# Macaron block on one core: all probabilities turned through DRAM, their diagonals loaded from there, the last job in halves

### What is the reference?

```python
# x: (8, 256, 128) f32; k0 (256, 512), k1 (512, 512), k2 (512, 128) booleans; s0, s1, s2 scalars
def ffn(x):
    h = concatenate([x, -x], axis=-1)
    h = relu(s0 * (h @ where(k0, 1., -1.))) * 2
    h = relu(s1 * (h @ where(k1, 1., -1.))) * 2
    return s2 * (h @ where(k2, 1., -1.))
def attn(x):
    q, k, v = split(x @ W_qkv + b_qkv, 3, axis=-1)
    A = softmax(where(tril, q @ k.T / sqrt(128), -inf))
    C = w0 * v_prev + w1 * v + w2 * v_next        # v one row up, v, v one row down; w = W_vconv
    return A @ C - diagonal(A)[:, :, None] * (w2 * v_next)
x = x + 0.5 * ffn(layernorm(x))
x = x + attn(layernorm(x))
x = x + 0.5 * ffn(layernorm(x))
```

### What was edited?

All 8 batches now turn their probabilities through DRAM, and none transposes them on TensorE. The diagonals are read from DRAM as single elements by a new transfer, and GpSimd multiplies them with the reciprocal sums; VectorE's cut is gone. The scalars are loaded as one row of three numbers at the start of ScalarE's queue and spread over the partitions by a matmul with ones; `cols` and `k2` are loaded once `k0` is there; the sign arithmetic goes from VectorE to GpSimd. The first layer 2 waits for each block of `w1` by itself. The last job writes its two halves of layer 3 to two PSUM banks, adds and stores them apart. The lists of steps of all engines are put in a new order (left out here but for a few lines).

```diff
-TURNED = [(1, 4), (1, 5), (1, 6), (1, 7), (2, 0), (2, 1), (3, 3), (3, 4), (2, 2), (2, 3), (3, 5), (3, 6), (2, 4)]
+TURNED = [(1, 4), (1, 5), (1, 7), (1, 6), (3, 0), (3, 1), (3, 2), (2, 0), (3, 3), (2, 1), (3, 4), (2, 2), (3, 5), (2, 3), (3, 6), (2, 4), (3, 7)]
...
+            def load_diagonal(job):
+                b, c = job[2], attn_copy(job)
+                wait_turned(sp, prob_turn(b), 4)
+                sp.wait_ge(shifted[c], SHIFTED * (b // ATTN_COPIES) + 48)
+                sp.dma_start(prob_diag[c][:], bass.AP(turned_probs.tensor, b * P * 3 * P, [[3 * P + 1, P], [2 * P, T]]), allow_slow_non_contiguous=True).then_inc(shifted[c], 16)
...
             def store(job):
+                if is_last(job):
+                    sp.wait_ge(half_added, 1)
+                    sp.dma_start(out[b, 0:P], x_sb[:, b, 0]).then_inc(stored, 16)
+                    sp.wait_ge(added[slot], n + 1)
+                    sp.dma_start(out[b, P:S], x_sb[:, b, 1]).then_inc(stored, 16)
+                    return
...
             def add_diagonal(job):
                 pool.wait_ge(diag_weight_ready[a], n + 1)
+                if DIAG_LOADED:
+                    pool.wait_ge(shifted[c], SHIFTED * (b // ATTN_COPIES + 1))
+                    nc.gpsimd.tensor_tensor(diag_weight[c][:], prob_diag[c][:], prob_inv[c][:], ALU.mult).then_inc(own_step, 1)
+                    pool.wait_ge(own_step, next(own_count))
...
             def softmax_weights(job):
                 dve.wait_ge(probs_ready[a], T * (n + 1))
+                if DIAG_LOADED:
+                    nc.vector.reciprocal(prob_inv[c][:], prob_sum[c][:]).then_inc(diag_weight_ready[a], 1)
+                    return
...
# TensorE, start
-            pe.wait_ge(warm_ready, 1)
-            warm_up(WARM_UP)
+            pe.wait_ge(warm_ready, 2)
+            warm_up(WARM_UP // 3)
+            spread_scales()
+            warm_up(WARM_UP - WARM_UP // 3)
...
             layer1_half(ffn1(1), 0)
-            transpose_projections()
             layer1_half(ffn1(1), 1)
+            warm_up(1)
             transpose_rows(ffn1(2))
-            for j in range(FB):
-                pe.wait_ge(w1_ready[j], 1)
-            layer2_half(ffn1(0), 0)
+            layer2_half(ffn1(0), 0, first=True)
...
# TensorE, later: four of these go, with ScalarE's four copy_prob_t
-            transpose_probs(attn(0))
```

More of the change, by code:

```diff
@@ L166, in macaron_kernel @@
         stats_done, weights_step = sem("stats_done"), sem("weights_step")
-        var_done, taps_done, prev_mid_done, diag_term_done = (sem(name) for name in ("var_done", "taps_done", "prev_mid_done", "diag_term_done"))
+        var_done, own_step = sem("var_done"), sem("own_step")
         def per_slot_sem(name, count):
@@ L364, in _ @@
             keep_blocks(ffn1(5))
+            keep_blocks(ffn1(7))
+            load_turned(ffn1(5))
             keep_blocks(ffn1(6))
-            load_turned(ffn1(5))
+            keep_values(attn(0))
+            load_turned(ffn1(7))
             load_turned(ffn1(6))
-            keep_values(attn(0))
             load_neighbours(attn(0))
-            keep_blocks(ffn1(7))
+            keep_probs(attn(0))
             keep_values(attn(1))
-            load_turned(ffn1(7))
+            load_diagonal(attn(0))
+            load_probs(attn(0))
             load_neighbours(attn(1))
+            keep_probs(attn(1))
             keep_values(attn(2))
+            load_diagonal(attn(1))
+            load_probs(attn(1))
             load_neighbours(attn(2))
+            keep_probs(attn(2))
+            keep_values(attn(3))
             keep_blocks(ffn2(0))
-            keep_values(attn(3))
+            load_diagonal(attn(2))
+            load_probs(attn(2))
+            load_neighbours(attn(3))
             load_turned(ffn2(0))
-            load_neighbours(attn(3))
+            keep_probs(attn(3))
             keep_blocks(ffn2(1))
-            keep_probs(attn(3))
+            load_diagonal(attn(3))
             keep_values(attn(4))
+            load_probs(attn(3))
             load_turned(ffn2(1))
-            load_probs(attn(3))
             load_neighbours(attn(4))
@@ L388, in _ @@
             keep_blocks(ffn2(2))
+            load_diagonal(attn(4))
+            load_neighbours(attn(5))
             load_probs(attn(4))
-            load_neighbours(attn(5))
             load_turned(ffn2(2))
+            keep_probs(attn(5))
             keep_blocks(ffn2(3))
-            keep_probs(attn(5))
-            load_turned(ffn2(3))
             keep_values(attn(6))
             load_probs(attn(5))
+            load_diagonal(attn(5))
+            load_turned(ffn2(3))
             keep_values(attn(7))
             load_neighbours(attn(6))
-            store(ffn2(0))
-            load_neighbours(attn(7))
             keep_probs(attn(6))
             keep_blocks(ffn2(4))
+            load_diagonal(attn(6))
             load_probs(attn(6))
@@ L405, in _ @@
             store(ffn2(1))
+            load_neighbours(attn(7))
+            keep_probs(attn(7))
+            load_probs(attn(7))
+            load_diagonal(attn(7))
             store(ffn2(3))
             store(ffn2(2))
+            store(ffn2(0))
+            store(ffn2(6))
             store(ffn2(4))
-            store(ffn2(6))
             store(ffn2(5))
             store(ffn2(7))
-            sp.wait_ge(stored, 16 * B)
+            sp.wait_ge(stored, 16 * (B + 1))
         @block.gpsimd
         def _(pool):
-            var_count, conv_count, diag_count = itertools.count(1), itertools.count(1), itertools.count(1)
+            var_count, own_count = itertools.count(1), itertools.count(1)
             def variance(job):
@@ L500, in _ @@
                                     base=P, pattern=[[-1, 2 * P]], channel_multiplier=1).then_inc(consts_ready, 1)
+            sign_weights()
             rstd(ffn1(0))
             rstd(ffn1(1))
+            scale_w1()
+            make_w2()
+            rstd(ffn1(2))
+            negate_tap()
+            make_w1_block(3)
             make_w1_block(2)
-            make_w1_block(3)
-            rstd(ffn1(2))
-            make_w1_block(1)
             rstd(ffn1(3))
-            make_w2()
             rstd_shift(ffn1(4))
-            negate_tap()
+            rstd_shift(ffn1(6))
             rstd_shift(ffn1(5))
-            rstd_shift(ffn1(6))
+            rstd_shift(ffn1(7))
             rstd_shift(attn(0))
+            rstd_shift(attn(1))
             split_lo_turned(ffn1(4))
-            rstd_shift(ffn1(7))
-            rstd_shift(attn(1))
-            split_lo_turned(ffn1(6))
             split_lo_turned(ffn1(5))
             rstd_shift(attn(2))
+            split_lo_turned(ffn1(7))
+            split_lo_turned(ffn1(6))
             pool.wait_ge(taps_ready, 1)
@@ L646, in copy_taps, with copy_scales @@
                 nc.scalar.copy(tap_rows[:], ps_attn[0][:, 0, 0:3 * P].rearrange("p (m d) -> p m d", d=D)).then_inc(taps_ready, 1)
+            def copy_scales():
+                act.wait_ge(s_cols_done, 1)
+                nc.scalar.copy(s_cols[:], ps_attn[1][:, 1, 0:3]).then_inc(s_cols_ready, 1)
+            act.dma_start(s_row[:], scalars).then_inc(scalars_loaded, 16)
             nc.scalar.preload_act_table(ACT.Exp)
-            act.wait_ge(consts_ready, 2)
-            act.dma_start(s_cols[:], scalars.partition_broadcast(P)).then_inc(scalars_loaded, 16)
+            copy_scales()
+            act.wait_ge(k0_loaded, 16)
             act.dma_start(cols[:], attn_cols).then_inc(cols_loaded, 16)
@@ L663, in _ @@
             h1_hi_half(ffn1(1), 1)
+            shift_projections()
             h2_hi_half(ffn1(0), 0)
+            ln_apply(ffn1(4))
             h1_hi_half(ffn1(2), 0)
-            ln_apply(ffn1(4))
-            shift_projections()
+            copy_taps()
+            h1_hi_half(ffn1(2), 1)
             h2_hi_half(ffn1(0), 1)
             ln_apply(ffn1(5))
-            copy_taps()
-            split_hi_xt(ffn1(3))
-            h1_hi_half(ffn1(2), 1)
+            ln_apply(ffn1(6))
             h2_hi_half(ffn1(1), 0)
@@ L674, in _ @@
             copy_mix()
[L675 removed]
+            split_hi_xt(ffn1(3))
+            ln_apply(ffn1(7))
             h2_hi_half(ffn1(1), 1)
[L677 to L678 removed]
             h2_hi_half(ffn1(2), 0)
             ln_apply(attn(0))
+            h2_hi_half(ffn1(2), 1)
+            copy_xt(attn(0))
+            h1_hi_half(ffn1(3), 0)
             h1_hi_half(ffn1(3), 1)
[L682 to L683 removed]
             copy_v(attn(0))
[L685 removed]
@@ L686, in _ @@
[L686 to L693, removed]
+            copy_mixed(attn(0))
+            split_hi_xt(ffn1(4))
+            split_hi_xt(ffn1(5))
+            ln_apply(attn(1))
+            softmax_exp(attn(0))
+            h2_hi_half(ffn1(3), 0)
+            copy_xt(attn(1))
+            split_hi_xt(ffn1(7))
@@ L694, in _ @@
+            split_hi_xt(ffn1(6))
+            h2_hi_half(ffn1(3), 1)
+            h1_hi_half(ffn1(4), 0)
+            copy_v(attn(1))
```

(219 more changed lines are left out.)

286 lines of the change are left out of this document (124 added, 162 removed).

### What did one profiled run look like?

One profiled execution on the slowest core, in us unless ns is written; L12 is line 12 of the kernel. 1 busy time (PEld: TensorE's weight loads), 2 busy tenths in 40 slices (PEclk: granted clock), 3 DMA queues, 4 the chain that ended last, 5 costly groups with the idle time before them and its releaser, 6 DMA issues.

```text
span 118.5 us, 3089 instructions
## 1 busy us (share of the span) xinstructions
PE 113.5 (96%) x1090; PEld 100.3 (85%) x1090; DVE 95.4 (80%) x312; ACT 77.1 (65%) x189; POOL 78.1 (66%) x167
## 2 busy tenths in 40 slices
PE   6888999999999999999999999999999999999990
PEld 2348899899898899999999899999889988988990
DVE  1989997975986977899997998889999987386551
ACT  4069599669687688697486789395666556843320
POOL 4678534553999989699998899987899864000000
DMA  3890011232425002444373435474535110000014
GB/s 87 155 326 11 6 36 57 63 106 60 121 61 131 6 0 62 115 113 114 63 203 80 107 107 160 69 194 141 122 78 155 43 51 6 6 0 0 0 44 133
DMA packets 25304, 10.04 MB, mean 85 GB/s; under 512 B 12729, under 2 KB 25161, under 8 KB 25289
## 3 DMA queue, kind: packets, MB, share of 16 engines
q1 hardware_dynamic: 24856, 9.78, 32.3%
q10 hardware_dynamic: 432, 0.07, 0.3%
HBM read 5.77 MB, written 4.07 MB: 83 GB/s over the span
## 4 chain that ended last, share of the span: by engine, by line
PE 90%; DMA 4%; DVE 2%; SPq 2%; issue 0%
PE ps_ffn L1153 19%; PE ps_ffn L1152 19%; PE ps_ffn L1164 5%; PE ps_ffn L1163 5%; PE ps_ffn L1139 5%; PE ps_attn L1234 5%; PE ps_attn L1152 4%; PE ps_ffn L1140 4%; PE ps_attn L1153 4%; DMA x_sb<-in_x 4%; PE ps_attn L1199 3%; PE ps_attn L1208 3%; PE ps_attn L1216 3%; PE ps_attn L1215 2%; PE ps_attn L1117 1%; PE ps_attn L1164 1%
## 5 line engine op out<-in xcount | busy, mean ns | idle before, releaser
L1153 PE MATMUL ps_ffn<-h_lo,w 128*128 128x256 f16 x208 | 46.8, 273 | 0.0
L1152 PE MATMUL ps_ffn<-h_hi,w 128*128 128x256 f16 x208 | 46.8, 273 | 0.0
L1153 PEld LDWEIGHTS ps_ffn<-h_lo,w 128*128 128x128 f16 x208 | 20.3, 98 | 2.8
L1152 PEld LDWEIGHTS ps_ffn<-h_hi,w 128*128 128x128 f16 x208 | 20.3, 98 | 2.4
L579 ACT ACTIVATE h_hi<-ps_ffn 128x512 f16<-128x512 f32 x26 | 15.4, 594 | 6.8 <-PE ps_ffn L1153 6.8
L852 DVE SCALAR_TENSOR_TENSOR h_lo<-ps_ffn,h_hi 128x512 f16<-128x512 f32 x26 | 17.5, 683 | 1.8 <-ACT h_hi L579 1.6
L845 DVE SCALAR_TENSOR_TENSOR h_lo<-ps_ffn,h_hi 128x512 f16<-128x512 f32 x26 | 17.4, 678 | 1.9 <-ACT h_hi L573 1.7
L573 ACT ACTIVATE h_hi<-ps_ffn 128x512 f16<-128x512 f32 x26 | 15.2, 594 | 4.1 <-PE ps_ffn L1140 3.7
L441 POOL TENSOR_TENSOR ln_rstd<-ln_var,neg_half 128x2 f32<-128x2 f32 x20 | 14.0, 702 | 1.7
L808 DVE BATCH_NORM_STATS2 ln_stats<-x_sb 128x6 f32<-128x128 f32 x48 | 11.4, 279 | 2.3 <-DMA x_sb<-in_x 2.0
L1164 PE MATMUL ps_ffn<-w,h_lo 128*128 128x128 f16 x104 | 12.9, 219 | 0.0
(11 more groups left out here) (116 smaller groups left out, 271.7 us busy)
## 6 DMA issues: line engine op xcount, KB each, us to landing
turned_blocks<-turned SPq DMA_DIRECT2D x36, 32.0 KB, 1.6
xt_rows<-turned_blocks SPq DMA_DIRECT2D x9, 128.0 KB, 2.2
neighbours<-v_rows SPq DMA_DIRECT2D x8, 128.0 KB, 1.9
v_above<-neighbours SPq DMA_DIRECT2D x8, 128.0 KB, 2.2
v_below<-neighbours SPq DMA_DIRECT2D x8, 128.0 KB, 2.4
out_y<-x_sb SPq DMA_DIRECT2D x8, 128.0 KB, 1.8
turned_probs<-prob_turned SPq DMA_DIRECT2D x16, 48.0 KB, 2.1
prob_t<-turned_probs SPq DMA_DIRECT2D x4, 192.0 KB, 2.8
```

The source lines that it names most:

```text
L1152: nc.tensor.matmul(dst, w, h1_hi[c][:, j], start=(j == 0), stop=False)
L1153: last = nc.tensor.matmul(dst, w, h1_lo[c][:, j], start=False, stop=(j == FB - 1))
```

### How fast was the old version?

| what | before |
|---|---|
| time, median of 3 | 121.07 us |
| time of the profiled execution / its span | 120.72 us / 118.5 us |
| PE (TensorE) busy | 113.5 us, 96% |
| DVE (VectorE) busy | 95.4 us, 80% |
| ACT (ScalarE) busy | 77.1 us, 65% |
| POOL (GpSimd) busy | 78.1 us, 66% |
| granted clock of PE | 1.00 |
| chain that ended last | PE 90%, DMA 4%, DVE 2%, SyncE's queue 2% |
| PE waits for another engine | 2.2 us in all, the last one ends at 9.25 us |
| write of a quarter of turned probabilities, to landing | 2.1 us |
| load of turned probabilities, to landing | 2.8 us |
| store of one batch, to landing | 1.8 us |

### Faster or slower?

Run time went up by 2.4%.

The changed kernel takes 123.7 us (median of 4 runs, 123.3 to 125.02) against 121.23 us for the kernel before in the same comparison: ratio 1.0245, 95% interval 1.0195 to 1.0296. It is slower by 2.5 us where 1.8 us less was forecast. The profiled execution took 123.76 us, with a span of 122.0 us. The two spans differ by 3.5 us, more than the medians' 2.5 us: the profiled execution of the kernel before (120.72 us) lies 0.5 us under its median, and it spent 2.2 us outside its span, the changed one 1.8 us.

What follows compares the result with a forecast made beforehand. The prediction took the sum of TensorE's steps, plus a short start and tail, as the bound: 121.07 - 1.3 + 0.2 - 0.25 - 0.3 = 119.4 us. With more density less new waits it said 119.3 us, between 117.9 and 121.0 us.

Steps and rivals of the forecast that it cites:

- That TensorE is full: TensorE from 9.25 us to its last matmul: busy without a gap, 20.00 of 20 us in both middle windows.
- a denser order: New order of steps: more density, less new waits, moves the forecast from 119.4 to 119.3 us.
- Transposes gone from TensorE: TensorE: twelve transposes of probabilities removed, 0.11 us each, 1.3 us saved.
- Start: Kernel start: scalars come sooner and k0 and x have the queues to themselves, 0.2 to 0.4 us saved.
- Tail: Kernel end: last addition by halves saves some 0.15 us, plus a little of the last store; 0.2 to 0.3 us together.
- That VectorE's relief counts for nothing: VectorE: loses sixteen cuts of 0.46 us, gains four turns of 0.57 us; no gain, as TensorE did not wait for it.
- The strongest way to the other side: GpSimd waits for diagonals or extra steps; TensorE gets 0.4 us gaps in eight batches, 3.2 us, ending at 122.5 us.
- The chance of 0.08: Whole kernel: chance given to being slower by over 2%; within 2% had 0.67, faster by over 2% 0.25.

### Why was the prediction wrong?

The main cause: the diagonals of the probabilities, which VectorE used to cut out, come through DRAM on SyncE's queue, which carries every other exchange of the kernel, and TensorE gets gaps that it did not have. With `make_w2` (GpSimd's step that waits for the weight block `k2`) moved to a later place the kernel took 122.47 us; with the eight loads of diagonals left out as well, and with them their term of the result, it took 120.33 us: 2.1 us less (2.3 us by the ratios to the kernel before, as the two ran on different chips). The gaps between TensorE's steps after 30 us fell from 3.2 to 1.2 us; the kernel before has none. The second cause is at the start: that move of `make_w2` behind the reciprocal deviation of batch 2 alone brought the time from 123.7 to 122.47 us, 1.2 us. The two add up to 3.4 us, more than the 2.5 us by which the change is slower; without them it is faster than before by 0.8% (interval 0.4 to 1.2%).

- That TensorE is full, so that the sum of its own steps sets the end, was right for the kernel before, where it was busy 20.00 of 20 us in the middle. It was carried over to the changed kernel without a reason, and this is the step that failed: the sum has no term for new waits, which were set off against a denser order and left a gain of 0.1 us. After, TensorE is busy 19.34 us from 50 to 70 us, and its gaps after 30 us sum to 2.9 us.
- Transposes gone from TensorE, 1.3 us: not run alone, but the books agree. With both causes removed the last matmul begins at 115.73 us against 115.52 us before. Less by 1.3 us of transposes and by a wait of 0.5 us at 9.25 us, which only the kernel before has; more by a first layer 1 0.4 us later (7.70 against 7.32 us), one warm-up matmul of 0.2 us, 1.2 us of small gaps after 30 us, and 0.2 us of gaps too small for that count: 0.2 us, as is seen.
- Start, forecast 0.2 to 0.4 us sooner: it is 1.57 us later at the first layer 2 (12.25 against 10.68 us). Two steps were read separately and never together: `k2` goes behind `k0`, and GpSimd's list has `make_w2` ahead of the reciprocal deviation. `k2` landed at 9.37 us, and GpSimd stood 2.49 us. Even with `k2` issued at once the kernel took 123.23 us, as GpSimd still stood 1.53 us. The first layer 1 begins at 7.69 us, against 7.32 us before. Two things stand ahead of it in the trace: the signs of the weights before the first reciprocal deviation on GpSimd, and a later start of `w0` on VectorE (4.85 against 4.49 us, a wait for `k0`). How much of the 0.4 us is the change is open, as in the experiments it began between 7.29 and 8.04 us; no trace has it clearly sooner than before, so the sooner start was not seen.
- Tail, forecast 0.25 us: 0.10 us. The addition is shorter by 0.13 us, but the two stores are issued one after the other.
- That VectorE's relief counts for nothing, as TensorE did not wait for it, was wrong in the new order. With the cuts back on VectorE, and the loads of diagonals gone, the kernel took 124.94 us, and TensorE waited 1.7 us for low float16 parts from it; the new order had spent the room.
- The strongest way to the other side was said to be a wait of GpSimd for the diagonals, eight gaps of 0.4 us, 122.5 us. The cause was right, its way was not: in the changed kernel GpSimd waits for a diagonal only once, 1.1 us. SyncE's queue is nearly full in the middle: from 50 to 90 us its issues take 34.0 us, 28.2 us before, and pauses over 0.3 us fall from 14 to 4. There the diagonal's load delays what stands behind it. With `make_w2` at its later place, the load of probabilities put ahead of that of the diagonals left the time at 122.47 us: TensorE's waits for probabilities went from 1.9 us to none, GpSimd's for diagonals rose from none to 2.4 us and VectorE's for GpSimd from 2.4 to 5.3 us. The chance of 0.08 was too small for a mechanism whose queue had not been looked at.

How the 2.1 us of the loads split is not shown. With the same eight places and waits, but two numbers instead of 256 scattered ones, the kernel took 121.3 us. By the medians about 1.2 us would hang on the scattered reads and their longer issue and 1.0 us on place and waits, but its interval (ratio 0.9953 to 1.0037) overlaps that of the kernel without the loads (0.988 to 0.9961). The Trainium skill, page "DMA: Bandwidth & Descriptors", section "Why small descriptors are slow (HBM only)", says that each packet and each descriptor carries a fixed overhead that small ones don't spread; the trace agrees in direction, with 1 KB in 272 packets taking 0.38 us to issue and 1.9 us to land, near the 2.1 us of a write of 48 KB. The same page, section "Issuing engines are not separate DMA queues", says that the time a sequencer needs to initiate a transfer is usually small beside the transfer; here 0.38 us stand beside 1.9 us to the landing, which fits, but the list issues almost without a pause where it matters, so there the small part delays the others too; what it delays them by was not measured alone.

Not settled: what the small gaps (1.2 us in all) in the kernel without both causes come from, whether the diagonals would cost as much with only four batches turned through DRAM, and whether another engine's queue would have carried them for less; none of these was tried.

### What carries over to other kernels?

When a change moves work from a compute engine to transfers, read the issuing queue as an engine of its own: its list, its pauses, and the time from the producer to the landing (here 9.1 us from the first write's issue to the landing of the probabilities for batch 3, with `make_w2` moved, where it was 7.1 us in the kernel before), before relief elsewhere is counted. Even a transfer of 1 KB takes an issue slot (0.38 us here) from everybody behind it, and reordering two loads on this full queue only changed who waits. A late load and the consumer's place in an in-order list have to be read together: a weight needed later can hold up one needed now.

### What was not expected of the hardware?

- The issue of a transfer on SyncE's queue depends on its form (medians): 0.24 us for two numbers in one partition, 0.38 us for 256 scattered ones, 0.40 to 0.47 us for 128 KB (0.35 to 0.47 us before the change), 0.62 us for a quarter of turned probabilities. The list goes on only behind it. Single ones took far longer, for example 1.85 us for one write of turned probabilities at 82.82 us in the kernel with `make_w2` moved.
- The same transfer takes very different times to land: `v_below`, 128 KB, took 2.2 to 4.8 us in the changed kernel and 2.2 to 4.1 us before; without the loads of the diagonals the longest was 3.6 us.
